# New banks, fewer unread products and a later rectifying in the first expert layer; slot tables marked by two engines

### What does this kernel compute?

```python
x = x + _L0_gnn_ref(_layernorm(x), ...)
x = x + _L0_ffn_ref(_layernorm(x)[None], ...)[0]   # 32 experts, one per node
x = x + _L1_gnn_ref(_layernorm(x), ...)
x = x + _L1_ffn_ref(_layernorm(x)[None], ...)[0]   # 8 experts, two per node
...
def _L0_ffn_ref(x, router_w, router_b, W1, b1, W2, b2):
    ...
    idx = jnp.argmax(xf @ router_w.T + router_b, axis=-1)
    h = jax.nn.relu(jnp.einsum('nd,ndh->nh', xf, W1[idx]) + b1[idx])   # 256 -> 64
    out = jax.nn.relu(jnp.einsum('nh,nhd->nd', h, W2[idx]) + b2[idx])  # 64 -> 256
    return out.reshape(x.shape)
```

### What was edited?

Expert loop: turned rows have banks 0 to 3, the hidden layer alternates between banks 4 and 5, the results between 6 and 7. There are eight result tiles instead of four. A group has three unread products instead of six, one ahead of the hidden layer and two ahead of the results. TensorE turns the next rows with no wait for the additions. VectorE puts the first addition ahead of the last split, and ScalarE rectifies the results of a group after the splits of the following one; loops take eight tiles per turn.

Slot tables: in each step of four columns, VectorE makes the lane marks of two with one operation, GpSimd those of the other two with one each. VectorE still makes all four tile marks.

```diff
+MINE = 2
...
+            m = min(len(step), MINE)
+            nc.vector.tensor_tensor(self.hot_lane[:, b % 2, 0:m, :], self.iota16[:, :].rearrange("p (o l) -> p o l", o=1).broadcast_to([P, m, P]),
+                                    self.lane[:, step[0]:step[0] + m].rearrange("p (m o) -> p m o", o=1).broadcast_to([P, m, P]), ALU.is_equal)
             for q in step:
                 i = q - step[0]
-                nc.vector.tensor_scalar(self.hot_lane[:, b % 2, i, :], self.iota16[:, :], self.lane[:, q:q + 1], None, ALU.is_equal)
                 last = nc.vector.tensor_scalar(self.hot_tile[:, b % 2, i, 0:T], self.iota16[:, 0:T], self.first[:, q:q + 1], float(q + 1), ALU.is_equal, ALU.mult)
...
+    def lane_marks(self, pool):
+
+        pool.wait_ge(self.lanes_ok, 1)
+        for b, step in enumerate(self.steps):
+            if b >= 2:
+                pool.wait_ge(self.hot_used, b - 1)
+            for q in step[MINE:]:
+                self.nc.gpsimd.tensor_scalar(self.hot_lane[:, b % 2, q - step[0], :], self.iota16[:, :], self.lane[:, q:q + 1], None, ALU.is_equal).then_inc(self.lane_hot, 1)
...
+            pe.wait_ge(self.lane_hot, sum(len(r[MINE:]) for r in self.steps[:b + 1]))
             pe.wait_ge(self.hot_full, b + 1)
...
-        y, xi = (space[:, j * 4:(j + 1) * 4, :] for j in range(2))
+        xi = space[:, 4:8, :]
+        y_rows = [space[:, 0:4, :], flat(w1_in[:, :, :, :])[:, 0:4 * D].rearrange("p (u f) -> p u f", u=4)]
+        y = lambda u: y_rows[u // 4][:, u % 4, :]
...
+        x_bank, h_bank, y_bank = (lambda u: bank[u]), (lambda u: bank[4 + u % 2]), (lambda u: bank[6 + u % 2])
...
-        out_ok = Landed(s, "y_written", 4)
+        out_ok = Landed(s, "y_written", 8)
...
+            route.lane_marks(pool)
             all_written(pool)
...
-                y_ok.done(sp, i * 4 + u)
-                sp.dma_start(rows(k.ys0, (i * 4 + u) * P, P), y[:, u, :]).then_inc(out_ok.sems[u], 16)
-            turns(sp, T, 4, save)
+                y_ok.done(sp, i * 8 + u)
+                sp.dma_start(rows(k.ys0, (i * 8 + u) * P, P), y(u)).then_inc(out_ok.sems[u], 16)
+            turns(sp, T, 8, save)
...
-            with act.Fori(0, T // 4) as i:
-                e = registers(nc, mybir.EngineType.Activation, route.expert[0:1, bass.ds(i * 4, 4)], E0 - 1)
+            def rectify(t, u):
+                y_add.done(act, t)
+                nc.scalar.activation(y(u), y(u), ACT.Relu).then_inc(y_ok.sem, 1)
+
+            def group(n, half):
+
+                e = registers(nc, mybir.EngineType.Activation, route.expert[0:1, n:n + 4] if isinstance(n, int) else route.expert[0:1, bass.ds(n, 4)], E0 - 1)
                 for u in range(4):
-                    h_ps.done(act, i * 4 + u)
-                    nc.scalar.activation(hT[:, u, :], bank[2 * u][0:F0, 0:P], ACT.Relu, bias=col(b1, e[u]), scale=1.0 / (XS * WS)).then_inc(h_ok.sem, 1)
+                    h_ps.done(act, n + u)
+                    nc.scalar.activation(hT[:, u, :], h_bank(u)[0:F0, 0:P], ACT.Relu, bias=col(b1, e[u]), scale=1.0 / (XS * WS)).then_inc(h_ok.sem, 1)
                 for u in range(4):
-                    columns(i * 4 + 4 + u, u)
-                for u in range(4):
-                    y_add.done(act, i * 4 + u)
-                    nc.scalar.activation(y[:, u, :], y[:, u, :], ACT.Relu).then_inc(y_ok.sem, 1)
+                    columns(n + 4 + u, u)
+                if not isinstance(n, int) or n:
+                    for u in range(4):
+                        rectify(n - 4 + u, (4 * half + 4 + u) % 8)
+            for half in range(2):
+                group(half * 4, half)
+            with act.Fori(1, T // 8) as i:
+                for half in range(2):
+                    group(i * 8 + half * 4, half)
+            for u in range(4):
+                rectify(T - 4 + u, 4 + u)
...
+            def add(i, n, u, slot, expert):
+                y_ps.done(v, n + u)
+                out_ok.slot(v, i, slot)
+                nc.vector.tensor_tensor(y(slot), y_bank(u)[:, 0:D], col(b2, expert), ALU.add).then_inc(y_add.sem, 1)
+            with v.Fori(0, T // 8) as i:
+                for half in range(2):
+                    n = i * 8 + half * 4
+                    e = registers(nc, mybir.EngineType.DVE, route.expert[0:1, bass.ds(n, 4)], E0 - 1)
+                    for u in range(3):
+                        column_rest(n + 4 + u, u)
+                    add(i, n, 0, half * 4, e[0])
+                    column_rest(n + 7, 3)
+                    for u in range(1, 4):
+                        add(i, n, u, half * 4 + u, e[u])
...
-            def unread(m):
+            def unread(to, m):
 
                 for _ in range(m):
-                    nc.tensor.matmul(bank[0][:, P:2 * P], k.ident[:, :], k.ident[:, :], start=True, stop=True)
+                    nc.tensor.matmul(to, k.ident[:, :], k.ident[:, :], start=True, stop=True)
 
             def four(n, i, half):
 
                 e = registers(nc, mybir.EngineType.PE, route.expert[0:1, bass.ds(n, 4)], E0 - 1)
                 for u in range(4):
-                    h_ok.slot(pe, n + u)
+                    h_ok.slot(pe, n + u + 2)
                     if u == 0:
-                        unread(2)
+                        unread(h_bank(u)[:, P:2 * P], 1)
                     x_ok.done(pe, n + u)
                     for part, (pw, px) in enumerate(passes):
                         for c in range(DC):
-                            last = nc.tensor.matmul(bank[2 * u][0:F0, 0:P], col(w1[pw][:, c], e[u]), xT[px][:, u, c * P:(c + 1) * P],
+                            last = nc.tensor.matmul(h_bank(u)[0:F0, 0:P], col(w1[pw][:, c], e[u]), xT[px][:, u, c * P:(c + 1) * P],
                                                     start=(part == 0 and c == 0), stop=(part == 2 and c == DC - 1))
                     last.then_inc(h_ps.sem, 1)
                 for u in range(4):
-                    y_add.slot(pe, n + u)
                     turn(i + half, 4 * (1 - half) + u)
                 for u in range(4):
+                    y_add.slot(pe, n + u + 2)
+                    if u == 0:
+                        unread(y_bank(u)[:, D:D + P], 2)
                     h_ok.done(pe, n + u)
-                    if u == 0:
-                        unread(4)
-                    x_ok.done(pe, n + 4 + u)
-                    nc.tensor.matmul(bank[2 * u + 1][:, 0:D], hT[:, u, :], col(w2, e[u]), start=True, stop=True).then_inc(y_ps.sem, 1)
+                    nc.tensor.matmul(y_bank(u)[:, 0:D], hT[:, u, :], col(w2, e[u]), start=True, stop=True).then_inc(y_ps.sem, 1)
```

More of the change, by code:

```diff
@@ L1308, in slots_in @@
         self.hot_ok, self.hot_full, self.hot_used = s.sem("slots_marked"), s.sem("slots_ready"), s.sem("slots_used")
+        self.lanes_ok, self.lane_hot = s.sem("lanes_known"), s.sem("lanes_marked")
         self.steps = [range(q, min(q + 4, n)) for q in range(0, n, 4)]
@@ L1330, in slots @@
             ch.link(nc.vector.scalar_tensor_tensor(self.lane[:, part], self.first[:, part], float(-P), self.place[j][:, :], ALU.mult, ALU.add))
+        v.sem_inc(self.lanes_ok, 1)
         for j in range(self.top):
@@ L1499, in columns @@
                 x_ps.done(act, t)
-                nc.scalar.activation(xT[0][:, u, :], bank[2 * u + 1][:, D:2 * D], ACT.Copy, scale=XS).then_inc(x_hi.sem, 1)
+                nc.scalar.activation(xT[0][:, u, :], x_bank(u)[:, 0:D], ACT.Copy, scale=XS).then_inc(x_hi.sem, 1)
             for u in range(4):
                 columns(u, u)
-            with act.Fori(0, T // 4) as i:
-                e = registers(nc, mybir.EngineType.Activation, route.expert[0:1, bass.ds(i * 4, 4)], E0 - 1)
+            def rectify(t, u):
[3 more added lines that the diff above has]
+                e = registers(nc, mybir.EngineType.Activation, route.expert[0:1, n:n + 4] if isinstance(n, int) else route.expert[0:1, bass.ds(n, 4)], E0 - 1)
                 for u in range(4):
-                    h_ps.done(act, i * 4 + u)
-                    nc.scalar.activation(hT[:, u, :], bank[2 * u][0:F0, 0:P], ACT.Relu, bias=col(b1, e[u]), scale=1.0 / (XS * WS)).then_inc(h_ok.sem, 1)
+                    h_ps.done(act, n + u)
+                    nc.scalar.activation(hT[:, u, :], h_bank(u)[0:F0, 0:P], ACT.Relu, bias=col(b1, e[u]), scale=1.0 / (XS * WS)).then_inc(h_ok.sem, 1)
                 for u in range(4):
-                    columns(i * 4 + 4 + u, u)
-                for u in range(4):
-                    y_add.done(act, i * 4 + u)
-                    nc.scalar.activation(y[:, u, :], y[:, u, :], ACT.Relu).then_inc(y_ok.sem, 1)
+                    columns(n + 4 + u, u)
[9 more added lines that the diff above has]
+                rectify(T - 4 + u, 4 + u)
         @block.vector
@@ L1596, in column_rest @@
                 x_hi.done(v, t)
-                nc.vector.scalar_tensor_tensor(xT[1][:, u, :], bank[2 * u + 1][:, D:2 * D], XS, xT[0][:, u, :], ALU.mult, ALU.subtract).then_inc(x_ok.sem, 1)
```

(9 more changed lines are left out.)

### Where does the old version spend its time?

The page is one execution under the profiler, slowest core; times in us unless marked ns, Lnnn a source line. Parts: engine busy times, 40 slices in busy tenths (PEclk is TensorE's granted clock), DMA queues, the critical chain, the costliest instruction groups (busy, mean ns, idle before and its releaser), DMA issues. The chain is left out here.

```text
span 3106.2 us, 49414 instructions
## 1 busy us (share of the span) xinstructions
PE 2079.5 (67%) x13355; PEld 1574.6 (51%) x13356; DVE 1801.6 (58%) x4427; ACT 1371.4 (44%) x3064; POOL 1564.0 (50%) x1492
## 2 busy tenths in 40 slices
PE   8999116655565555655566546857133599999998
PEld 5555004443344433443444444645133388988887
DVE  5422226666565565665566884345488686656565
ACT  4555125554454544545454123523134664444443
POOL 0066645666666666666662313543650155555554
PEclk9999557777777877776777657978555599999999
DMA  7577434444444444444441632565442162222332
GB/s 232 206 269 280 158 90 110 131 122 116 126 123 120 130 119 123 127 119 120 122 121 37 168 107 82 140 140 133 98 114 65 35 183 49 45 47 46 49 48 27
DMA packets 194692, 363.31 MB, mean 117 GB/s; under 512 B 52783, under 2 KB 127126, under 8 KB 187983
## 3 DMA queue, kind: packets, MB, share of 16 engines
q0 software_dynamic: 78160, 187.31, 25.2%
q1 hardware_dynamic: 106126, 171.10, 16.5%
q10 hardware_dynamic: 10240, 2.95, 0.4%
HBM read 246.22 MB, written 117.28 MB: 117 GB/s over the span
## 5 line engine op out<-in xcount | busy, mean ns | idle before, releaser
L834 POOL DMA_INDIRECT sum_ring<-h_tab,gnn_edge_row x880 | 837.7, 952 | 484.9 <-issue 244.8
L1107 PE MATMUL sum_bank<-sum_ring,sum_one_hot 128*128 128x264 f32 x1760 | 619.0, 498 | 218.0 <-DVE nodes_acc L971 110.6
L1107 PEld LDWEIGHTS sum_bank<-sum_ring,sum_one_hot 128*128 128x128 f32 x1760 | 402.5, 244 | 348.9 <-issue 276.5
L878 ACT ACTIVATE sum_one_hot_T<-sum_distance,sum_pick_unit 128x1024 f16<-128x1024 bf16 x110 | 126.3, 1148 | 625.7 <-remote 616.8
L2243 POOL DMA_INDIRECT out_dram<-moe_y,slots_nodes x112 | 193.3, 1726 | 259.7 <-ACT moe_y L2265 237.7
L964 DVE TENSOR_TENSOR sum_ring<-sum_ring,sum_bank 128x1024 f32<-128x1024 f32 x220 | 266.5, 1212 | 94.1 <-ACT sum_ring L906 93.1
L885 ACT ACTIVATE sum_distance_by_lane<-all_iota,gnn_minus_local 128x128 bf16<-128x128 f32 x880 | 267.4, 386 | 0.1
L2417 PE MATMUL moe_bank<-moe_w_high,slots_early 128*128 x896 | 245.0, 273 | 6.8 <-DVE moe_w_low L1745 6.8
L2417 PE MATMUL moe_bank<-moe_w_high,moe_hidden_low 128*128 x896 | 245.1, 274 | 0.0
L2417 PE MATMUL moe_bank<-moe_w_low,slots_early 128*128 x896 | 245.1, 274 | 0.0
L2234 POOL DMA_INDIRECT moe_tile<-normal,slots_rows x116 | 136.4, 1176 | 188.5 <-PEq L71 134.5
(11 more groups left out here) (451 smaller groups left out, 4555.8 us busy)
## 6 DMA issues: line engine op xcount, KB each, us to landing
h_tab<-rows_h_rows SPq DMA_DIRECT2D x49, 1056.0 KB
sum_local_rows<-local_tab SPq DMA_DIRECT2D x110, 256.0 KB
slots_stage<-in_L_ffn_W_dram SPq DMA_DIRECT2D x14, 1024.0 KB
sum_ring<-h_tab,gnn_edge_row POOLq DMA_INDIRECT x880
mask_tab<-rows_masks POOLq DMA_DIRECT2D x7, 1560.0 KB
sum_masks<-mask_tab SPq DMA_DIRECT2D x28, 390.0 KB
results<-moe_tiles SPq DMA_DIRECT2D x80, 128.0 KB
g_tab<-gnn_rows_out SPq DMA_DIRECT2D x49, 132.0 KB
```

Of the source, the lines that this page charges most:

```text
L834: nc.gpsimd.indirect_dma_start(ring[:, t % (RING * ST), :], None, k.h_tab, bass.IndirectOffsetOnAxis(k.edge_row[:, t:t + 1], 0)).then_inc( ...
L1107: last = nc.tensor.matmul(sum_b[j][:, 0:W0], hot[:, m % 3, t, :], ring[:, m % RING * ST + t, :], start=(u == 0), stop=(u == G - 1))
```

### What were the times without the change?

| | us |
|---|---|
| median of three runs | 3088.62 |
| profiled execution, own time | 3107.93 |
| its span | 3106.2 |
| first slot table, marks from the first to the last | 1857.1 to 1877.2 |
| expert loop, first to last TensorE product | 1889 to 2049 |
| second slot table, same marks | 2406.9 to 2451.6 |
| TensorE busy (67% of the span) | 2079.5 |
| VectorE busy (58%) | 1801.6 |
| ScalarE busy (44%) | 1371.4 |
| GpSimd busy (50%) | 1564.0 |

### What was predicted before the run?

TensorE, fed in turn by ScalarE and VectorE, was taken to pace the first expert layer. Loop 20 us (20 groups, 1.3 less 0.3 us each) plus tables 7 make 27, less 4 for crowded transfers: 3066 us, range 3050 to 3083.

### Did it help?

Slower: a run takes 1.0% more time than it did.

| | before | after |
|---|---|---|
| median | 3090.15 us (3088.12 to 3096.96, 4 runs) | 3118.11 us (3117.75 to 3121.20, 4 runs) |
| profiled execution, own time / span | 3107.93 / 3106.2 us | 3121.20 / 3119.1 us |
| expert loop, first turned row to last result product | 159.4 us | 191.5 us |
| granted clock in it | 0.95 | 0.74 |

The ratio is 1.0100, 95% interval [1.0082, 1.0119]: 28 us slower, where 3066 us was forecast, some 23 us faster. The profiled execution of the kernel before is none of the four runs in its median, and it took 18 us more than that median.

A forecast was written before the change was run, and what follows sets the result against it.

The forecast's parts named there:

- 0.3 us a group for the bank waits: Expert loop: two banks instead of four for hidden layer and results cost 0.3 us off a 1.3 us gain per group.
- strongest way to slower: Expert loop: fewer unread products halve the clock, a group taking 1 us above today's; 3102 us; slower given 0.05.
- The 5.6 us of TensorE work: Expert loop: TensorE's work per group, said to become 8.5 us if the clock falls to half.
- Dropping three unread products: Expert loop: six unread products cost 1.87 us a group on TensorE; with three, 0.9 us goes.
- The waiting addition: Expert loop: two additions wait 2.43 us for the store freeing their tile, delaying ScalarE; TensorE stands 0.78 us.
- that term: Expert loop: eight result tiles and later rectifying remove the additions' wait; 0.4 of TensorE's 0.78 us a group kept.
- Slot tables: Both slot tables: VectorE drops four lane marks for one wider operation, 0.4 us a ring, some 7 us in all.
- VectorE's wide mark: Slot tables: one wider VectorE operation of about 0.3 us replaces four lane marks.
- a ring of two steps: Slot tables: marks, scaling, products, marks again; 3.7 us, 0.4 us saved each, about 12 rings in second stage, 6 in first.
- A lane mark takes GpSimd: Slot tables: a 128-element mark estimated at 0.4 to 0.5 us on GpSimd; four fit the 3.7 us ring.
- The terms that were to pay: Expert loop: fewer unread products 0.9 us and shorter addition wait 0.4 us a group; slot tables some 7 us.

### Why was the prediction wrong?

**The main cause is the pair of hidden banks.** The kernel became 1.0% slower, 3118.11 against 3090.15 us, and the expert loop alone grew by 32.1 us. With the hidden layer put back on four banks and the rest of the change kept (but for a wait of the turned rows that came with it, and one unread product that moved behind a wait), the loop took 161.6 us instead of 191.5, the granted clock was 0.90 instead of 0.74, and the kernel was as fast as the one before on the same chip (ratio 0.9998, interval 0.9982 to 1.0014). This run was made on another chip than the change, so its ratio says more than the difference of the loops. Four banks for the results as well left the kernel as it was (1.0002). Four result banks with the hidden layer still on its pair were not tried, so it stays open whether they too would have kept the clock up.

**The step that failed: 0.3 us a group for the bank waits.** The prediction named the wait of a third product for the reading of the first, and took 0.3 us a group for hidden layer and results together. The mechanism was right and the size was not. Two runs with the same six unread products, eight result tiles and late rectifying give the size at full clock: 7.04 us a group with the old banks, 8.38 with the new ones and the new order of turned rows and first addition. That is 1.34 us, more than four times the estimate. The traces show it at both pairs. In the hidden layer ScalarE starts reading 1.28 us after the first hidden product began with six unread products, 1.83 us in the trace of the change itself, although one reading takes only 0.36 us; TensorE has issued two tiles by then and stands, 1.02 us in a group with six unread products and 1.44 us in one of the change itself. In the results, TensorE needs 3.09 us from the first product to the next group, against 1.92 before, as it waits for VectorE's additions; with four result banks it is 1.92 again. The clock came on top.

**The clock went with the gaps and the missing products together.** The prediction had this as its strongest way to slower, at 3102 us, with three unread products as the cause. Three unread products on the old banks kept the clock at 0.93 and made the loop 8.4 us shorter (3084.94 us, ratio 0.9983). Six of them on the new banks brought the clock back to 0.91, but the loop still took 180.5 us (3108.68 us, ratio 1.0068). So the waits cost most by themselves, 180.5 - 159.4 = 21 us at nearly the old clock; only both together gave 0.74 and 191.5 us. The 5.6 us of TensorE work that this way to slower went by are a little low: 0.90 of 7.48 us, less the 0.9 saved, are 5.8. The Trainium skill, page "TensorE: Matmul & The Clock Gate", section "A second HAM failure mode: psum-queue depth-cycling", tells of a kernel whose cycling through banks left short idle times between groups of matmuls, so that the clock went back and forth between its two levels. The traces here agree: in the loop of the change the clock is 1.00 from 1958.3 to 1965.0 us and 0.50 from there to 1978.6, and so on, with 0.74 in the mean.

**Dropping three unread products: 0.9 us a group, or 18 us, was forecast.** Alone it gave 8.4 us in the loop and about 5 us in the kernel. The 0.9 is too much, because the 0.71 and 1.16 us of the two sets reach into the products behind them. From the start of a set to the next product it takes 0.64 and 0.99 us with six unread products, and 0.41 and 0.54 with three, so 0.68 us a group is saved. A product that fills a wait gives back only what the wait behind it leaves: the result products' wait for VectorE's split, behind the larger set, grew from 2.8 to 6.4 us over most of the loop.

**The waiting addition: the prediction took its 2.43 us for the store that frees the result tile.** The releaser given in the row was a transfer of an unrelated table, and to read it as the store was a guess. The four stores of the group before had moved all of their packets by 2011.3 us, 4.4 us before the addition began. With eight result tiles instead of four and the rectifying a group later, and the rest of the kernel as before, the addition still waits 2.41 us. It started 0.23 us ahead of ScalarE's reading of the next hidden layer, which depends on TensorE alone, and only after the next hidden products were out; so by these times both waited for TensorE. Eight tiles and later rectifying did shorten the loop by 8.1 us (3082.86 us, ratio 0.9980), because ScalarE came to the hidden layer 2.28 us after the first hidden product began, and not 3.46. The direction of that term was right and its size near (0.4 us a group forecast and measured), but its reason was not: that was luck.

**Slot tables: 7 us were forecast, 2.1 us came in the trace, and none that the runs resolve (ratio 1.0002 alone, interval 0.9989 to 1.0015).** VectorE's wide mark takes 426 ns, not 300, so ScalarE starts 1.21 us after VectorE's first mark instead of 1.41: 0.20 us saved in a ring of two steps, where 0.4 was forecast. Of it 0.09 us is lost again between ScalarE's start and the products, and the ring takes 3.57 us against 3.70. The products still wait for ScalarE's scaling. A lane mark takes GpSimd 616 ns, not 400 to 500; its four marks (2.69 us) still fit into the ring, so they hold nothing up. The Trainium skill's page "Trainium Architecture — The Big Picture", section "The five engines, in one table", calls GpSimd two times slower than VectorE in elementwise streaming. Here a mark of the same shape took 248 ns on VectorE and 616 ns on GpSimd, 2.5 times.

**What became of the forecast gain.** With four hidden banks the kernel was only level with the one before. The terms that were to pay gave 8.4 and 8.1 us in the loop when each was run alone, and about nothing in the tables. With four hidden banks and the pair of result banks TensorE still took 3.20 us from the first result product to the next group. With four result banks that fell to 1.92, and a wait of the turned rows, brought in by the repair, grew in its place.

### What carries over to other kernels?

A small number of banks is safe only if the reader's start, measured from the writer's first instruction in the trace, and its reading are over before the writer has done its work in the other banks; read that delay from a row (here 1.3 to 1.8 us), and do not build it from the durations of the two instructions. Before a wait is put down to a buffer, look whether it ends when that buffer's transfer lands. Gaps on TensorE and fewer unread products are two halves of one clock risk: with either alone the clock stayed above 0.9, with both it fell to 0.74.

### What did the runs show of the hardware?

An engine that reads TensorE's products starts late, as the profile has them. In the run with eight result tiles and the old banks, the additions and ScalarE's first reading start at 1963.82 and 1964.05 us, after the last of 24 hidden products was issued, though the first hidden product began at 1961.77. With two hidden banks the row of products ends after two tiles, and ScalarE starts 1.28 us after the first hidden product began (1941.71 - 1940.43, with six unread products) or 1.83 us (with three). The end of the row is not always what it waits for: with three unread products on the old banks ScalarE started 1.97 us after the first hidden product (1956.21 - 1954.24), ahead of the fourth tile's products at 1956.48. The ends of matmuls are modelled in the profile, so it stays open whether the signal or the execution itself lags behind the recorded starts; no run here tells them apart.
